# Normalisations ahead of attentions and experts: from VectorE to ScalarE, with a shift made by Pool

## The chip, the cores and the metric

One Trainium2 chip, all 8 cores. Each core computes 2 of the 16 sequences and holds all weights it needs; the cores do not talk to each other. The metric is the device time of the slowest core in microseconds (us).

## What is computed

Four residual layers, each a conditioned attention and a mixture of experts, on x of 16 x 128 tokens x 128 channels in float32. Ahead of every one of the eight parts stands a layer norm without weights:

```python
def _layernorm(x, axis=-1, eps=1e-05):
    m = jnp.mean(x, axis=axis, keepdims=True)
    v = jnp.var(x, axis=axis, keepdims=True)
    return (x - m) / jnp.sqrt(v + eps)
...
x = x + _L0_xcond_ref(ctx_1024, _layernorm(x, axis=-1), ...)   # attention in a window
x = x + _L0_ffn_ref(_layernorm(x, axis=-1), ...)               # 8 experts, gelu, top 2
x = x + _L1_xcond_ref(_layernorm(x, axis=-1), ctx_1024, ...)   # 16 heads, 120 keys
x = x + _L1_ffn_ref(_layernorm(x, axis=-1), ...)               # 16 gated experts and a shared one
x = x + _L2_xcond_ref(_layernorm(x, axis=-1), ctx_1024, ...)   # 16 heads
x = x + _L2_ffn_ref(_layernorm(x, axis=-1), ...)               # 8 experts, relu
x = x + _L3_xcond_ref(_layernorm(x, axis=-1), ctx_1024, ...)   # 16 heads
x = x + _L3_ffn_ref(_layernorm(x, axis=-1), ...)               # 8 experts, gelu
```

## The kernel before, in words

A core's two sequences are two groups g of 128 tokens, tokens on the partitions, x as a tile of 128 x 256. All experts of a layer are computed for all tokens and weighed by the routing. The two groups run against each other: while one group is in an attention, which is a chain of small steps, TensorE (PE) fills the time with experts of the other. Attentions are called by w and g, where w = 0, 1, 2 are those of layers 1, 2, 3 of the reference; expert layers are called by i = 0 to 3 and g.

Between an attention's end and the experts that follow it (and the other way round) stand the same steps. VectorE (DVE) adds the part's result to x (`project`, L1131, or `add_expert`, L1172), takes statistics (`heads_stats`, `experts_stats`, through `variance`, L1011 and L1014); Pool raises the variance to -0.5 (`heads_root`, `experts_root`, through `root`, L763); DVE applies (x - mean) * rstd (`heads_apply`, `experts_apply`, through `normalise`, L1020) into `xq` or `xa`; PE turns it (`heads_front`, L1309, `experts_front`, L1385); ScalarE (ACT) copies the turned tile out of PSUM (L893, L853); then come the queries, or the logits and the experts' first products. Pool's `heads_bias` (L775) waits for the applied tile, since it writes x. A normalisation of this kind runs 14 times: for 3 attentions and 4 expert layers, in 2 groups each. The first attention, over a window, normalises in another way and is not touched.

An expert is four products into one of two PSUM banks (`hidden`), an activation by ACT (`gelu`: four of 128 columns with a bias in layers 0 and 2, one of 512 columns in layer 3), and four products into the bank psY (`out`), which DVE adds to x, weighed (L1172). PE may go two experts ahead of ACT. The gated layer 1 has instead five steps (`swish`), each with a tanh by ACT (`gates`, L975) and two multiplications by DVE (L1195, L1203), and then weighing (`weigh`, L1211) and `down`.

Every engine runs its instructions in order, and waits are on semaphores. The order is set ahead of the run: `steps()` lists all steps with an engine, an assumed cost and what each comes after; `plan()` picks for each step in turn the engine's next by earliest start and a number out of the table `URGENCY`; `kept_warm` then fills PE's planned gaps with products of a zero tile (`still`). So a change of a cost, an engine or the table moves steps on all engines. Weights come in through the queue of SyncE, which the plan does not touch.

```python
            def normalise(kind, n, groups, src, dst, done):
                dve.wait_ge(s[f"{kind}_rstd"], n + 1)
                for g in groups:
                    last = dve.tensor_scalar(dst(g), src(g), mv[kind][:, g, 0:1], rstd[kind][:, g:g + 1], ALU.subtract, ALU.mult)
                last.then_inc(s[done], 1)
```

Of the kernel before, what the change touches and what calls it, by code (L numbers as in the profile page):

```python
# [256 lines left out]
def handover(a, b):  # L257
# [8 lines left out]
    ('pool', 'heads_root', 0, 1): 6, ('pool', 'heads_root', 1, 0): 19, ('pool', 'heads_root', 1, 1): 18, ('pool', 'heads_root', 2, 0): 16,
    ('pool', 'heads_root', 2, 1): 17, ('pool', 'key_bias', 0): 27, ('pool', 'key_bias', 1): 9, ('pool', 'key_bias', 2): 19,
    ('pool', 'keys', 0, 0): 14, ('pool', 'keys', 0, 1): 20, ('pool', 'keys', 0, 2): 6, ('pool', 'keys', 0, 3): 19, ('pool', 'keys', 1, 0): 24,
    ('pool', 'keys', 1, 1): 27, ('pool', 'keys', 1, 2): 21, ('pool', 'keys', 1, 3): 23, ('pool', 'keys', 2, 0): 7, ('pool', 'keys', 2, 1): 27,
    ('pool', 'keys', 2, 2): 12, ('pool', 'keys', 2, 3): 19, ('pool', 'pair_keys', 0): 23, ('pool', 'pair_keys', 2): 10,  # L270
    ('pool', 'pair_queries', 0): 3, ('pool', 'pair_queries', 1): 9, ('pool', 'pair_queries', 2): 22, ('pool', 'post_root', 0): 18,
    ('pool', 'post_root', 1): 14, ('pool', 'query_bias', 0): 23, ('pool', 'query_bias', 1): 23, ('pool', 'query_bias', 2): 29,
    ('pool', 'tau_of_rows'): 29, ('pool', 'weights', 0, 0): 14, ('pool', 'weights', 0, 1): 9, ('pool', 'weights', 1, 0): 7,
    ('pool', 'weights', 1, 1): 22, ('pool', 'weights', 2, 0): 4, ('pool', 'weights', 2, 1): 26, ('pool', 'weights', 3, 0): 22,
    ('pool', 'weights', 3, 1): 20, ('pool', 'window_root', 0): 9, ('pool', 'window_root', 1): 2, ('pool', 'zero_values'): 10,
    ('scalar', 'comb', 0, 0): 28, ('scalar', 'comb', 0, 1): 27, ('scalar', 'comb', 2, 0): 12, ('scalar', 'comb', 2, 1): 10,
    ('scalar', 'exp', 0, 0, 0): 4, ('scalar', 'exp', 0, 0, 1): 11, ('scalar', 'exp', 0, 1, 0): 12, ('scalar', 'exp', 0, 1, 1): 27,
    ('scalar', 'exp', 1, 0, 0): 9, ('scalar', 'exp', 1, 0, 1): 13, ('scalar', 'exp', 1, 1, 0): 7, ('scalar', 'exp', 1, 1, 1): 10,
    ('scalar', 'exp', 2, 0, 0): 21, ('scalar', 'exp', 2, 0, 1): 14, ('scalar', 'exp', 2, 1, 0): 15, ('scalar', 'exp', 2, 1, 1): 5,
    ('scalar', 'exp_table'): 18, ('scalar', 'experts_front', 0, 0): 4, ('scalar', 'experts_front', 0, 1): 19, ('scalar', 'experts_front', 1, 0): 10,  # L280
    ('scalar', 'experts_front', 1, 1): 9, ('scalar', 'experts_front', 2, 1): 22, ('scalar', 'experts_front', 3, 0): 23,
    ('scalar', 'experts_front', 3, 1): 22, ('scalar', 'gate', 0, 0): 28, ('scalar', 'gate', 0, 1): 17, ('scalar', 'gate', 1, 0): 17,
    ('scalar', 'gate', 1, 1): 10, ('scalar', 'gate', 2, 0): 21, ('scalar', 'gate', 2, 1): 14, ('scalar', 'gate', 3, 0): 22,
    ('scalar', 'gate', 3, 1): 11, ('scalar', 'gates', 0, 0): 26, ('scalar', 'gates', 0, 1): 0, ('scalar', 'gates', 0, 2): 9,
    ('scalar', 'gates', 0, 3): 28, ('scalar', 'gates', 0, 4): 16, ('scalar', 'gates', 1, 0): 28, ('scalar', 'gates', 1, 1): 12,
# [1299 lines left out]
```

## Time and profile before

| | |
|---|---|
| time, median of 3 runs | 173.23 us (173.21 to 173.46) |
| the profiled execution | 173.8 us |
| its span, slowest core (core 2) | 172.0 us; the cores lie between 170.0 and 172.0 |
| PE busy | 160.5 us (93%), 1852 instructions |
| DVE busy | 85.1 us (49%), 272 |
| ACT busy | 91.9 us (53%), 245 |
| Pool busy | 41.7 us (24%), 124 |
| granted TensorE clock | 1.0 in all 40 slices |
| weights read | 18.09 MB, the last of them issued at 54 us |

The profile is of one execution, on its slowest core, and all numbers of a trace below belong to that core unless another is named. An engine's busy time counts instructions that compute. Matmuls are pipelined and their ends are modelled, so PE's busy share says when it had work, not how fast it ran. A float32 product of 128 x 128 x 128 shows as two matmul records.

### The profile page before, as it was taken

What the parts mean: (1) busy time and instruction counts of PE and PEld (TensorE: products, weight loads), DVE (VectorE), ACT (ScalarE), POOL (GpSimd) and SP (SyncE); (2) the same over time, 40 slices, a digit from 0 to 9 for tenths busy, and PEclk for the clock granted to TensorE, in tenths of its full rate; (3) what the DMA queues carried; (4) which work ended last, traced back from release to release, by engine and by line L of the source; (5) the groups of instructions that cost most, each with busy time, mean ns of one, the idle gap of its engine ahead of it and who ended that gap; (6) DMA issues with size and microseconds to landing.
All of it is one profiled execution on the core that took longest, in us unless ns stands there. A gap on an engine that the chain in (4) does not pass through costs nothing.

```text
span 172.0 us, 4870 instructions; the slowest of 8 cores (170.0 to 172.0 us)
## 1 busy us (share of the span) xinstructions
PE 160.5 (93%) x1852; PEld 149.3 (87%) x1852; DVE 85.1 (49%) x272; ACT 91.9 (53%) x245; POOL 41.7 (24%) x124
## 2 busy tenths in 40 slices
PE   7988699999999788989999999999999999999993
PEld 7867599999989767778889999999988899999992
DVE  2983122547336986578765626334543462442111
ACT  2666576564898351324756454665656427724240
POOL 8224733540004730214066000330001500022000
PEclk9999999999999999999999999999999999999999
DMA  5899999799910998000000000000000000000000
GB/s 138 213 263 341 323 307 366 264 322 312 328 72 0 358 293 330 6 4 0 4 0 0 4 4 0 0 2 4 4 0 6 0 0 4 0 4 15 0 4 15
DMA packets 3942, 18.52 MB, mean 108 GB/s; under 512 B 704, under 2 KB 2128, under 8 KB 3152
## 3 DMA queue, kind: packets, MB, share of 16 engines
q1 hardware_dynamic: 3632, 17.97, 32.1%
q8 instruction: 15, 0.25, 0.6%
q10 hardware_dynamic: 288, 0.25, 0.5%
q14 instruction: 7, 0.06, 0.1%
HBM read 18.09 MB, written 0.13 MB: 106 GB/s over the span
## 4 chain that ended last, share of the span: by engine, by line
PE 70%; DVE 8%; DMA 6%; issue 5%; SPq 5%; ACT 4%; POOL 1%; ACTq 0%; DVEq 0%; POOLq 0%
PE psY L1230 27%; PE psH L1230 24%; PE psS L1230 16%; DMA moeA<-in_moe 6%; SPq L678 3%; PE psM L1230 1%; DVE m_pad L1110 1%; ACT hT L965 1%; DVE gated_h L1203 1%; DVE gated_h L1195 1%; ACT probs L914 1%; ACT L965 1%; PE psH L1462 1%; SPq L700 1%; ACT L914 1%
## 5 line engine op out<-in xcount | busy, mean ns | idle before, releaser
L965 ACT ACTIVATE hT<-psH,small 128x128 f32<-128x128 f32 x128 | 36.4, 370 | 26.0 <-PE psH L1230 20.1
L1230 PE MATMUL psY<-moeA,hT 128*128 128x128 f32 x256 | 36.0, 280 | 1.2 <-ACT hT L965 0.6
L1230 PE MATMUL psH<-xnT,moeA 128*128 128x128 f32 x256 | 34.2, 277 | 1.9 <-DMA moeA<-in_moe 1.5
L1230 PEld LDWEIGHTS psY<-moeA,hT 128*128 128x128 f32 x256 | 31.4, 191 | 3.0 <-ACT hT L965 1.1
L1230 PEld LDWEIGHTS psH<-xnT,moeA 128*128 128x128 f32 x256 | 31.3, 192 | 2.3 <-DMA moeA<-in_moe 1.8
L1172 DVE SCALAR_TENSOR_TENSOR x<-psY,comb,x 128x128 f32<-128x128 f32 x32 | 11.2, 349 | 26.8 <-PE psY L1230 24.2
L763 POOL TENSOR_TENSOR rstd_experts<-mv_experts,half 128x1 f32<-128x1 f32 x8 | 4.5, 558 | 65.2 <-DVE mv_experts L1014 65.2
L961 ACT ACTIVATE hT<-psH 128x512 f32<-128x512 f32 x16 | 9.6, 597 | 16.8 <-PE psH L1230 14.9
L1230 PE MATMUL psY<-moeB,hT 128*128 128x128 f32 x128 | 18.2, 280 | 0.0
L1230 PE MATMUL psH<-xnT,moeB 128*128 128x128 f32 x128 | 17.5, 277 | 0.0
L1230 PEld LDWEIGHTS psY<-moeB,hT 128*128 128x128 f32 x128 | 15.9, 191 | 0.6 <-ACT hT L965 0.2
L1230 PEld LDWEIGHTS psH<-xnT,moeB 128*128 128x128 f32 x128 | 15.8, 192 | 0.3 <-issue 0.2
L1110 DVE TENSOR_REDUCE m_pad<-psS 128x8 f32<-128x960 f32 x12 | 13.4, 1151 | 4.2 <-PE psS L1230 4.2
L914 ACT ACTIVATE probs<-psS 120x1024 f32<-120x1024 f32 x12 | 11.7, 1020 | 5.2 <-PE psS L1230 5.1
L1172 DVE SCALAR_TENSOR_TENSOR acc<-psY,comb,acc 128x128 f32<-128x128 f32 x14 | 4.9, 348 | 16.3 <-PE psY L1230 15.9
L1230 PE MATMUL psH<-xnT,gated_w 128*128 128x128 f32 x80 | 10.6, 282 | 1.7 <-DVE gated_h L1203 1.4
L1230 PEld LDWEIGHTS psH<-xnT,gated_w 128*128 128x128 f32 x80 | 9.5, 191 | 2.5 <-DVE gated_h L1203 1.9
L1230 PE MATMUL psH<-still 128*128 128x128 f32 x44 | 8.2, 341 | 1.0 <-DVE still L995 1.0
L1119 DVE RECIPROCAL rden<-psS 128x128 f32<-128x128 f32 x6 | 5.7, 956 | 6.3 <-PE psS L1230 6.3
L740 POOL TENSOR_TENSOR keys_of<-keys_of,keyrows 128x240 f32<-128x240 f32 x12 | 8.1, 695 | 2.9 <-ACT keys_of L905 2.9
L1230 PEld LDWEIGHTS psH<-still 128*128 128x128 f32 x44 | 7.4, 251 | 1.2 <-DVE still L995 1.0
L1230 PE MATMUL psS<-q_shift,keys_of 21*120 21x128 f32 x192 | 6.9, 280 | 0.3 <-DVE q_shift L1115 0.3
(172 smaller groups left out, 229.0 us busy)
## 6 DMA issues: line engine op xcount, KB each, us to landing
moeB<-in_moe SPq DMA_DIRECT2D x1, 4096.0 KB, 17.9
moeA<-in_moe SPq DMA_DIRECT2D x1, 4096.0 KB, 17.0
moeA<-in_moe SPq DMA_DIRECT2D x3, 1024.0 KB, 12.2
gated_w<-in_gated SPq DMA_DIRECT2D x1, 1920.0 KB, 19.9
heads<-in_heads SPq DMA_DIRECT2D x3, 516.0 KB, 13.9
moeA<-in_moe SPq DMA_DIRECT2D x2, 512.0 KB, 10.6
heads<-in_heads SPq DMA_DIRECT2D x3, 256.0 KB, 15.4
first<-in_first SPq DMA_DIRECT2D x1, 192.0 KB, 4.0
```

Of the source, the lines that this page charges most:

```text
L678: queue.dma_start(buf[:, lo:hi], t[name][:, lo:hi]).then_inc(s[done], 16)
L700: sp.dma_start(b2_0[0:E8, :], t["b2_0"]).then_inc(s["b2_in"], 16)
L740: pool.tensor_tensor(keys_of[w][:, cols], keys_of[w][:, cols], keyrows[:, 0:GK], ALU.add).then_inc(s["k_done"], 1)
L763: pool.tensor_tensor(rstd[kind][:, cols], mv[kind][:, cols, 1], half[:, cols], ALU.pow).then_inc(s[f"{kind}_rstd"], 1)
L914: act.activation(probs[:, n * 8 * P:(n + 1) * 8 * P], psS[0:KEYS, 2 * n:2 * n + 2, :].rearrange("p j c -> p (j c)"), ACT.Exp, scale=SCALE) ...
L961: act.activation(dst[:, :], bank, ACT.Gelu).then_inc(s["h_ready"], 1)
L965: last = act.activation(dst[:, cols], bank[:, cols], ACT.Relu if i == 2 else ACT.Gelu, bias=b1)
L1110: dve.reduce_max(m_rows, psS[:, rows_of, 0:NJ * KEYS].rearrange("p r (j k) -> p r j k", k=KEYS), AX_X).then_inc(s["max_ready"], 1)
L1119: dve.reciprocal(rden[:, :], ps_den).then_inc(s["rden_ready"], 1)
L1172: dve.scalar_tensor_tensor(acc_of(i, g), ps_y, comb[g][:, e:e + 1], xa[g][:, :] if i == 0 and e == 0 else acc_of(i, g), ALU.mult, ALU.add) ...
L1195: dve.scalar_tensor_tensor(gated_h[:, cols], silu[:, (n % 2) * 2 * P:(n % 2 + 1) * 2 * P], 1.0, psH[:, c % 2, 0:2 * P], ALU.add, ALU.mult) ...
L1230: return pe.matmul(o, l, r, start=start, stop=stop)
```

## The change

The norm is written as x * rstd + (-mean * rstd). Pool makes the second term, one number per token, in a tile `shift_heads` or `shift_experts`, right behind its power and after a wait for it. ACT applies the norm as an Identity activation with rstd as scale and the shift as bias, both per token, after a wait for the shift. DVE's `normalise` and the two steps that called it are gone. In `steps()` the two steps move to ACT, Pool's step costs 0.72 instead of 0.6, and all of the table `URGENCY` has other numbers.

```diff
-        root = add("pool", "heads_root", *a, cost=0.6, after=[stats])
-        ap = add("vector", "heads_apply", *a, cost=0.27, after=[root], rank=0)
+        root = add("pool", "heads_root", *a, cost=0.72, after=[stats])
+        ap = add("scalar", "heads_apply", *a, cost=0.25, after=[root], rank=0)
...
-        root = add("pool", "experts_root", *a, cost=0.6, after=[stats])
-        ap = add("vector", "experts_apply", *a, cost=0.26, after=[root], rank=1)
+        root = add("pool", "experts_root", *a, cost=0.72, after=[stats])
+        ap = add("scalar", "experts_apply", *a, cost=0.25, after=[root], rank=1)
...
 URGENCY = {
-    ('pool', 'experts_root', 0, 0): 4, ('pool', 'experts_root', 0, 1): 9, ('pool', 'experts_root', 1, 0): 28, ('pool', 'experts_root', 1, 1): 4,
...
+        shift_of = {k: sb(f"shift_{k}", [P, G]) for k in ("heads", "experts")}
...
+            def shifted(kind, n, g):
+                pool.wait_ge(s[f"{kind}_rstd"], n + 1)
+                pool.tensor_scalar(shift_of[kind][:, g:g + 1], mv[kind][:, g, 0:1], rstd[kind][:, g:g + 1], -1.0, ALU.mult, ALU.mult).then_inc(s[f"{kind}_shift"], 1)
+
             def heads_root(w, g):
                 root("heads", turn_a(w, g), slice(g, g + 1))
+                shifted("heads", turn_a(w, g), g)
...
             def experts_root(i, g):
                 root("experts", turn_f(i, g), slice(g, g + 1))
+                shifted("experts", turn_f(i, g), g)
...
+            def normalise(kind, n, g, dst, done):
+                act.wait_ge(s[f"{kind}_shift"], n + 1)
+                act.activation(dst, tok(x, g), ACT.Identity, bias=shift_of[kind][:, g:g + 1], scale=rstd[kind][:, g:g + 1]).then_inc(s[done], 1)
+
+            def heads_apply(w, g):
+                normalise("heads", turn_a(w, g), g, tok(xq, g), "xq_ready")
+
+            def experts_apply(i, g):
+                normalise("experts", turn_f(i, g), g, xa[g][:, :], "xn_ready")
...
-            def normalise(kind, n, groups, src, dst, done):
-                dve.wait_ge(s[f"{kind}_rstd"], n + 1)
-                for g in groups:
-                    last = dve.tensor_scalar(dst(g), src(g), mv[kind][:, g, 0:1], rstd[kind][:, g:g + 1], ALU.subtract, ALU.mult)
-                last.then_inc(s[done], 1)
```

The order moves with it. PE, from the product that ends attention (2,0) (`wo,attnT`) to the queries of (2,1); psH is a hidden product, psY one that sums an expert, moeB holds layer 2 and moeA layer 3. Before:

```order
173 L1230 MATMUL psS<-wo,attnT 128x128
174 L1230 MATMUL psY<-moeB,hT 128x128 x3
175 L1230 MATMUL psH<-xnT,moeB 128x128 x4
176 L1230 MATMUL psY<-moeB,hT 128x128 x3
177 L1385 MATMUL psM<-first,xa 128x128
178 L1230 MATMUL psY<-moeB,hT 128x128
179 L1230 MATMUL psH<-xnT,moeA 128x128
180 L1230 MATMUL psY<-moeB,hT 128x128 x4
181 L1230 MATMUL psH<-xnT,moeA 128x128 x7
182 L1230 MATMUL psM<-small,xnT 128x8
183 L1309 MATMUL psS<-first,xq 128x128
```

And with the change, from the row behind that product on:

```order
176 L1235 MATMUL psY<-moeB,hT 128x128 x4
177 L1235 MATMUL psH<-xnT,moeB 128x128 x3
178 L1235 MATMUL psY<-moeB,hT 128x128 x4
179 L1390 MATMUL psM<-first,xa 128x128
180 L1235 MATMUL psH<-xnT,moeB 128x128
181 L1235 MATMUL psY<-moeB,hT 128x128 x4
182 L1235 MATMUL psH<-xnT,moeA 128x128 x3
183 L1235 MATMUL psY<-moeB,hT 128x128 x4
184 L1235 MATMUL psH<-xnT,moeA 128x128 x5
185 L1235 MATMUL psM<-small,xnT 128x8
186 L1235 MATMUL psY<-moeA,hT 128x128 x2
187 L1314 MATMUL psS<-first,xq 128x128
```

Between the attention's end and the turned experts' norm now stand 11 products instead of 10; between the last sum of layer 2 (the last psY of moeB) and the turned heads' norm stand 5 hidden products, the logits and 2 sums instead of 7 hidden products and the logits.

ACT at the same place; probs is the attention's exp, hT a gelu or relu, th the gate of the routing, xnT and xqT the turned norms' copies. Before:

```order
91 L965 ACTIVATE hT<-psH,small 128x128 x8
92 L853 ACTIVATE xnT<-psM 128x128
93 L961 ACT_TABLE_LOAD
94 L961 ACTIVATE hT<-psH 128x512 x2
95 L932 ACTIVATE th<-gap 128x1
96 L893 ACTIVATE xqT<-psS,keyrows 128x128
97 L899 ACTIVATE q<-psS,q_bias 128x128
```

With the change:

```order
108 L982 ACTIVATE hT<-psH,small 128x128 x7
109 L934 ACTIVATE xa<-x,shift_experts,rstd_experts 128x128
110 L982 ACTIVATE hT<-psH,small 128x128
111 L860 ACTIVATE xnT<-psM 128x128
112 L982 ACTIVATE hT<-psH,small 128x128 x4
113 L978 ACT_TABLE_LOAD
114 L978 ACTIVATE hT<-psH 128x512
115 L949 ACTIVATE th<-gap 128x1
116 L934 ACTIVATE xq<-x,shift_heads,rstd_heads 128x128
117 L978 ACTIVATE hT<-psH 128x512
118 L900 ACTIVATE xqT<-psS,keyrows 128x128
119 L906 ACTIVATE q<-psS,q_bias 128x128
```

The experts' norm stands between two activations of one expert, the heads' norm behind the gate, and the copy of the turned heads' norm behind one more gelu.

DVE in the gated layer of group 0, beside the norm of attention (0,1); `gated_h<-silu,psH` and `gated_h<-gated_h,psH` are a step's two multiplications, lg, mx, gap and ix the routing. Before:

```order
95 L1195 SCALAR_TENSOR_TENSOR gated_h<-silu,psH 128x256
96 L1203 TENSOR_TENSOR gated_h<-gated_h,psH 128x256
97 L1195 SCALAR_TENSOR_TENSOR gated_h<-silu,psH 128x256
98 L1020 TENSOR_SCALAR xq<-x,mv_heads,rstd_heads 128x128
99 L1203 TENSOR_TENSOR gated_h<-gated_h,psH 128x256
100 L1148 COPY lg<-psM 128x17
101 L1149 MAX mx<-lg 128x8
102 L1150 TENSOR_TENSOR gap<-mx 128x1
103 L1153 MAX_INDEX ix<-mx,lg 128x8
```

With the change:

```order
91 L1153 COPY lg<-psM 128x17
92 L1154 MAX mx<-lg 128x8
93 L1155 TENSOR_TENSOR gap<-mx 128x1
94 L1200 SCALAR_TENSOR_TENSOR gated_h<-silu,psH 128x256
95 L1208 TENSOR_TENSOR gated_h<-gated_h,psH 128x256
96 L1158 MAX_INDEX ix<-mx,lg 128x8
97 L1200 SCALAR_TENSOR_TENSOR gated_h<-silu,psH 128x256
98 L1208 TENSOR_TENSOR gated_h<-gated_h,psH 128x256
```

The norm is gone from between the second step's multiplications, and the routing stands ahead of the first step. On PE the four sums of the group's last expert now stand ahead of the next attention's keys and values instead of between them, and on ACT the experts' norm, its turned copy and four activations for the keys stand ahead of the first tanh, where before two of those four stood ahead of the copy.

## Rows read from the trace of the kernel before

**Rows 1.** Busy time by stretch (us, then each engine's busy time and instructions).

```profile
19.16:54.00 34.84, 34.45 (x381) 32.88 (x382) 13.73 (x40) 24.06 (x71) 9.55 (x31) 1.00 0.79 265
54.00:89.60 35.60, 32.33 (x437) 28.28 (x435) 27.09 (x72) 16.08 (x38) 11.34 (x28) 1.00 0.34 120
89.60:131.40 41.80, 41.80 (x537) 39.45 (x536) 19.69 (x57) 23.71 (x77) 7.24 (x20) 1.00 0.01 2
131.40:168.46 37.06, 35.69 (x398) 34.37 (x398) 13.26 (x40) 16.95 (x28) 4.55 (x15) 1.00 0.01 3
```

The columns are PE, PE's weight loads, DVE, ACT and Pool, then granted clock, DMA share and GB/s.

**Rows 2.** Spans of the cores.

```profile
core 2: 172.0 us, clock 1.000
...
core 4: 170.0 us, clock 1.000
```

**Rows 3.** Timeline of PE: start, duration, in brackets the idle time before.

```profile
19.16 0.71 PE L1230 MATMUL psH<-xnT,moeA 128*128 128x128 f32 x4 [1.53 <-DMA moeA<-in_moe]
```

**Rows 4.** Timeline, all engines: the experts' norm of (3,0).

```profile
128.35 0.49 PE L1230 MATMUL psS<-wo,attnT 128*128 128x128 f32 x2
...
129.80 0.55 POOL L763 TENSOR_TENSOR rstd_experts<-mv_experts,half 128x1 f32<-128x1 f32 x1 [14.86 <-DVE mv_experts L1014]
...
130.46 0.35 DVE L1020 TENSOR_SCALAR xa<-x,mv_experts,rstd_experts 128x128 f32<-128x128 f32 x1 [0.50 <-POOL rstd_experts L763]
130.91 0.28 PE L1385 MATMUL psM<-first,xa 128*128 128x128 f32 x1
...
131.80 0.49 PE L1230 MATMUL psH<-xnT,moeA 128*128 128x128 f32 x2 [0.39 <-ACT xnT L853]
```

**Rows 5.** Groups by line: count, busy us, mean ns, idle before.

```profile
L794 POOL TENSOR_SCALAR oh<-first,ixf,w 128x8 f32<-128x8 f32 (+1 forms) x8 | 3.3, 412 | 0.8
L789 POOL TENSOR_SCALAR w<-th 128x1 f32<-128x1 f32 x8 | 1.5, 190 | 0.6 <-ACT th L932 0.5
...
L905 ACT ACTIVATE keys_of<-psS,k_bias,of_half 128x240 f32<-128x240 f32 x12 | 5.8, 550 | 1.9 <-PE psS L1230 1.8 <-POOL k_bias L826 0.2
L853 ACT ACTIVATE xnT<-psM 128x128 f32<-128x128 f32 x8 | 2.2, 281 | 3.7 <-PE psM L1385 3.7
L899 ACT ACTIVATE q<-psS,q_bias 128x128 f32<-128x128 f32 x6 | 2.2, 367 | 3.3 <-PE psS L1230 3.3
```

**Rows 6.** Chain that ended last: start, us, what (eight records are four products).

```profile
157.83 0.89 PE psY L1230 x8
```

**Rows 7.** Gated layer, group 0: timeline, and busy time as in rows 1.

```profile
57.92 1.16 PE L1230 MATMUL psH<-xnT,gated_w 128*128 128x128 f32 x8 [0.89 <-DVE gated_h L1203]
58.12 0.37 DVE L1020 TENSOR_SCALAR xq<-x,mv_heads,rstd_heads 128x128 f32<-128x128 f32 x1
...
65.02 1.16 PE L1230 MATMUL psY<-gated_w,gated_h 128*128 128x128 f32 x8 [0.88 <-DVE gated_h L1211]
...
54.20:67.80 13.60, 11.29 (x133) 9.87 (x133) 12.26 (x34) 5.40 (x16) 5.97 (x14) 1.00 0.86 303
```

**Rows 8.** Timeline near 88 us: Pool and DVE.

```profile
88.08 2.64 POOL L740 TENSOR_TENSOR keys_of<-keys_of,keyrows 128x240 f32<-128x240 f32 x4
88.15 0.71 DVE L1020 TENSOR_SCALAR xa<-x,mv_experts,rstd_experts 128x128 f32<-128x128 f32 x1 [0.38 <-POOL rstd_experts L763]
```

**Rows 9.** Timeline, all engines: the heads' norm of (2,1).

```profile
132.13 1.06 PE L1230 MATMUL psY<-moeB,hT 128*128 128x128 f32 x8
...
134.26 0.55 POOL L763 TENSOR_TENSOR rstd_heads<-mv_heads,half 128x1 f32<-128x1 f32 x1 [3.91 <-DVE mv_heads L1014]
134.58 0.29 PE L1230 MATMUL psM<-small,xnT 128*128 128x8 f32 x2
135.25 0.33 PE L1309 MATMUL psS<-first,xq 128*128 128x128 f32 x1 [0.38 <-DVE xq L1020]
135.78 0.20 ACT L932 ACTIVATE th<-gap 128x1 f32<-128x1 f32 x1 [0.40 <-DVE gap L1150]
```

More of the change, by code:

```diff
@@ L266 @@
[L266 to L285, printed above, removed]
@@ new lines @@
+    ('pool', 'pair_queries', 1): 21, ('pool', 'pair_queries', 2): 10, ('pool', 'post_root', 0): 17, ('pool', 'post_root', 1): 8,
+    ('pool', 'query_bias', 0): 18, ('pool', 'query_bias', 1): 26, ('pool', 'query_bias', 2): 3, ('pool', 'tau_of_rows'): 0,
+    ('pool', 'weights', 0, 0): 11, ('pool', 'weights', 0, 1): 20, ('pool', 'weights', 1, 0): 17, ('pool', 'weights', 1, 1): 17,
+    ('pool', 'weights', 2, 0): 16, ('pool', 'weights', 2, 1): 22, ('pool', 'weights', 3, 0): 27, ('pool', 'weights', 3, 1): 16,
@@ new lines @@
+    ('scalar', 'experts_front', 2, 0): 25, ('scalar', 'experts_front', 2, 1): 27, ('scalar', 'experts_front', 3, 0): 21,
+    ('scalar', 'experts_front', 3, 1): 16, ('scalar', 'gate', 0, 0): 10, ('scalar', 'gate', 0, 1): 20, ('scalar', 'gate', 1, 0): 10,
+    ('scalar', 'gate', 2, 0): 20, ('scalar', 'gate', 2, 1): 17, ('scalar', 'gate', 3, 0): 11, ('scalar', 'gate', 3, 1): 13,
+    ('scalar', 'gates', 0, 0): 11, ('scalar', 'gates', 0, 1): 14, ('scalar', 'gates', 0, 2): 14, ('scalar', 'gates', 0, 3): 1,
@@ new lines @@
+    ('tensor', 'hidden', 3, 1, 2): 0, ('tensor', 'hidden', 3, 1, 3): 10, ('tensor', 'hidden', 3, 1, 4): 13, ('tensor', 'hidden', 3, 1, 5): 19,
+    ('tensor', 'hidden', 3, 1, 6): 21, ('tensor', 'hidden', 3, 1, 7): 28, ('tensor', 'keys', 0): 29, ('tensor', 'keys', 1): 23,
+    ('tensor', 'keys', 2): 28, ('tensor', 'logits', 0, 0): 6, ('tensor', 'logits', 0, 1): 10, ('tensor', 'logits', 1, 0): 10,
+    ('tensor', 'logits', 1, 1): 13, ('tensor', 'logits', 2, 0): 2, ('tensor', 'logits', 2, 1): 2, ('tensor', 'logits', 3, 0): 27,
@@ new lines @@
+    ('tensor', 'logits', 3, 1): 9, ('tensor', 'maxima', 0, 0): 24, ('tensor', 'maxima', 0, 1): 9, ('tensor', 'maxima', 1, 0): 19,
+    ('tensor', 'maxima', 1, 1): 23, ('tensor', 'maxima', 2, 0): 7, ('tensor', 'maxima', 2, 1): 17, ('tensor', 'out', 0, 0, 0): 5,
+    ('tensor', 'out', 0, 0, 1): 24, ('tensor', 'out', 0, 0, 2): 19, ('tensor', 'out', 0, 0, 3): 3, ('tensor', 'out', 0, 0, 4): 10,
+    ('tensor', 'out', 0, 0, 5): 17, ('tensor', 'out', 0, 0, 6): 21, ('tensor', 'out', 0, 0, 7): 10, ('tensor', 'out', 0, 1, 0): 8,
@@ new lines @@
+    ('tensor', 'scores', 1, 1): 2, ('tensor', 'scores', 2, 0): 8, ('tensor', 'scores', 2, 1): 14, ('tensor', 'shift', 0, 0): 4,
+    ('tensor', 'shift', 0, 1): 15, ('tensor', 'shift', 1, 0): 8, ('tensor', 'shift', 1, 1): 16, ('tensor', 'shift', 2, 0): 12,
+    ('tensor', 'shift', 2, 1): 5, ('tensor', 'swish', 0, 0): 19, ('tensor', 'swish', 0, 1): 29, ('tensor', 'swish', 0, 2): 26,
+    ('tensor', 'swish', 0, 3): 21, ('tensor', 'swish', 0, 4): 25, ('tensor', 'swish', 1, 0): 12, ('tensor', 'swish', 1, 1): 12,
@@ new lines @@
+    ('vector', 'route', 2, 1): 12, ('vector', 'route', 3, 0): 8, ('vector', 'route', 3, 1): 10, ('vector', 'shift', 0, 0): 17,
+    ('vector', 'shift', 0, 1): 23, ('vector', 'shift', 1, 0): 8, ('vector', 'shift', 1, 1): 6, ('vector', 'shift', 2, 0): 28,
+    ('vector', 'shift', 2, 1): 13, ('vector', 'silu', 0, 0): 4, ('vector', 'silu', 0, 1): 27, ('vector', 'silu', 0, 2): 21,
+    ('vector', 'silu', 0, 4): 26, ('vector', 'silu', 1, 0): 1, ('vector', 'silu', 1, 1): 26, ('vector', 'silu', 1, 2): 24,
@@ L410 @@
+    ('vector', 'window_tables'): 4,
 }
@@ L978, in _ @@
                   "window_align": window_align, "window_values": window_values, "window_tanh": window_tanh, "gelu_table": gelu_table, "exp_table": exp_table,
-                  "heads_front": heads_front, "keys": keys, "queries": queries, "exp": exp, "experts_front": experts_front,
+                  "heads_front": heads_front, "keys": keys, "queries": queries, "exp": exp, "experts_front": experts_front, "heads_apply": heads_apply, "experts_apply": experts_apply,
                   "gate": gate, "comb": comb_turned, "spread": spread_comb, "gelu": gelu, "gates": gates}
```

260 lines of the change are left out of this document (126 added, 134 removed).

## The prediction

> **What bounds the kernel now.** (w,g) names a layer and one of its two groups of tokens. I read the busy time by stretch first [rows 1]. The reader is to see that TensorE (PE) works all but 0.4 us of the 34.84 us after 19.16, all of the 41.80 us from 89.6 to 131.4, and all but 1.4 us of the 37 us after that; only from 54 to 89.6 does it stand for 3.3 us of 35.6. VectorE (DVE) and ScalarE (ACT) work 13 to 27 us in these stretches. So the time is PE's work plus PE's waits, and a change to DVE, ACT or Pool counts only where it makes such a wait longer or shorter. Next come the spans of the cores [rows 2] and PE's last wait for weights [rows 3]: the slowest core stands 1.53 us at 19.16 for the third expert's weights, so what comes later by less than that ahead of it is free there.
>
> **What each normalisation costs, before and after.** There are 14: six ahead of attentions, eight ahead of experts. Rows 4 show one, the experts' of layer 3, group 0: the product that ends the attention starts at 128.35, DVE adds it to x and takes the statistics, Pool's power ends at 130.35 (129.80 + 0.55), DVE applies at 130.46, and PE turns the result at 130.91. From the power's end to PE this is 0.11 + 0.35 + 0.10 = 0.56 us, and from the product's start to the power's end 2.00.
>
> After the change, Pool multiplies mean by rstd after its power, and ACT applies. Neither instruction is in this trace. Pool's step is 128x1, one pointer and one constant: nearest are 190 ns (two constants, 128x1) and 412 ns (two pointers, 128x8) [rows 5]; I take 0.28, between them. ACT's step is Identity over 128 columns with bias and scale as pointers: an Identity of that size with one pointer took 367 ns, a copy with none 281 (its group of xnT), and one with both pointers over 240 columns 550 [rows 5]. A second pointer should cost what the first did, so 367 + 86 = about 0.46, bounded by 0.37 and 0.55. With three hops at the 0.10 of rows 4 (power to shift, shift to ACT, ACT to PE) the way is 0.10 + 0.28 + 0.10 + 0.46 + 0.10 = 1.04 us: **0.48 us longer per normalisation**, from 0.30 with the low prices to 0.69 with the high ones. DVE loses 14 x about 0.37 = 5.1 us of work, ACT gains 6.4, Pool 3.9. The Identity loads no table: L899 and L905 run it beside gelu and exp, and the program has eight table loads before and after.
>
> What the 0.48 costs depends on how many products PE has between the end of x and the turned norm, and the new order changes that. Four products take 0.89 [rows 6], one 0.22.
>
> **Up to 54 us: 0.** Group 0's first norm comes 0.48 later; the 1.53 of [rows 3] hides it on the slowest core. On a core without that wait it would count, but such a core has up to 2.0 us less span [rows 2]. Bounds 0 and +0.4.
>
> **54 to 72 us: -0.2.** Here DVE is the limit: busy 12.26 of 13.60 us, and PE waits 0.89 and 0.88 us for its results [rows 7]. The attention's norm (0.37 at 58.12) stands between two steps of the gated experts, and it leaves. The new order also moves the last expert's sum ahead of the next keys, so DVE's chain of normalisations starts some 0.85 us earlier against PE. Against that, ACT now has the experts' norm, then both pairs of keys (four of 0.55), ahead of the first gate, and must stand until Pool's shift is there; the first gated step then comes after the keys, where before half the keys went first and nothing stood. In the order I reckon the chain to come out 0.2 ahead: the 0.37 that DVE drops less what ACT holds up. Bounds: -1.2 (two thirds of PE's two waits, 1.8 us) and +0.4 (no relief, and the later norm in full).
>
> **72 to 131 us and 148 to 153 us: +0.3 in all.** The same sum as below at the heads' norm of (2,0), the experts' of (2,1) and (3,1): PE has 11, 13 and 12 products to lay over ways of 2.8 to 3.0 us, that is 2.5, 2.9 and 2.7 us. Waits of 0.3, 0.1 and 0.3 come out; I take half, since PE's changes of shape fill some of it (the 11 products of rows 4 took 2.56, not 2.45). Bounds 0 and +0.8. At 88 us a price falls away as well: DVE's apply took 0.71 there while Pool added keys, against 0.35 elsewhere [rows 8], and ACT takes it over. PE stood only briefly there, and ACT must now slip the norm between two pairs of keys, so I set this at zero. The Trainium skill (SBUF — State Buffer, the section on the shared port of VectorE and GpSimd) says that VectorE's fast copies and tensor_scalars and GpSimd lock one another out for a whole instruction while ScalarE waits for nobody; that agrees with the 0.71 and would make each such meeting a gain of 0.36, but only one of 14 applies shows it, so the sum would be lower by 0.3 at most.
>
> **131 to 137 us: +0.7.** (3,0): 2.00 + 1.04 = 3.04 us from the product's start, over 12 products (2.7, with changes of shape 2.8): a wait of 0.25. Before, PE waited 0.39 one step later, for the copied norm [rows 4]; now five products (1.1 us) stand there, so that wait goes: -0.14. (2,1): before, the last product of layer 2 ended at 133.02 (132.13 + 0.89), the power at 134.81, and PE waited 0.38 for the apply [rows 9]. After, the way is 1.79 + 1.04 = 2.83, and ACT has the gate of (3,0) ahead of the apply: the gate starts 1.20 after the logits (135.78 against 134.58 [rows 9]), the logits come five products (1.1) after the sum, so at 2.3, and the apply ends near 2.9, PE starts at 3.0. PE has seven products and the logits, 1.8 us. The wait is 1.2 in place of 0.38: +0.8. The turned norm's copy then stands behind a gelu of 0.6: up to +0.1. Sum 0.7 or a little more; bounds +0.2 and +1.0.
>
> **Sum:** 0 - 0.2 + 0.3 + 0.7 = +0.8 us. The profiled execution took 173.8 (span 172.0, 1.8 around it), so it would be 174.6; it lies 0.6 above the median of the runs shown, 173.23, so I forecast a median of **174.0 us**.
>
> **Rivals.** (1) *DVE's relief wins* (faster). Place: the gated stage, 54 to 68. Price: two thirds of PE's two waits there, -1.2, with +0.2 at (2,1) and +0.1 for the rest: 172.3. It decides if the first wait of 0.89 falls under 0.3. For it: DVE at 90% [rows 7], a norm of 0.37 out of its chain, keys moved behind the sum. Against it: ACT's norm and keys stand ahead of the first gate. The Trainium skill (ScalarE: Activation LUTs, the rules for kernel authors) speaks the other way, for additions and multiplications on VectorE; the 0.35 against 0.46 above agrees with that, and it is the forecast's side.
> (2) *The fillers cover it* (no change). The new order puts one or two more products ahead of most norms, 0.2 to 0.4 us, near the 0.48. If that covers all but (2,1), and (2,1) comes at +0.4 against -0.4 in the gated stage: 173.2. Against it: (2,1) has no more products ahead of it than before.
> (3) *ACT stands in line* (slower still). ACT runs in order; a norm that waits for Pool holds the gelus behind it, and PE waits for gelus within two experts. In 19 to 54 ACT is busy 24 of 35 us, so a lost 0.2 at five of the eight experts' norms gives another +1.0: 175.0. Against it: most norms stand behind a gelu that ends as late as the shift.
>
> **How the numbers follow.** Forecast 0.45, (1) 0.25, (2) 0.20, (3) 0.10. About 0.2%, 0.35 us, is what a measurement can tell from no change. Faster by more: 0.25; within: 0.20; slower: 0.55. All low bounds at once would be 172.2 (0 - 1.2 + 0 + 0.2), all high ones 175.8; they hardly fall together, so the range is 172.4 to 175.0, which takes in most of (1), all of (2) and part of (3). The likeliest case's own range is 173.5 to 174.9.
>
> **What would show it.** Right: PE's wait for the turned heads' norm near 135 grows from 0.38 to about 1.2; the waits near 57.9 and 65 change by less than 0.4 in sum; the apply takes 0.44 to 0.48 on ACT and the shift 0.2 to 0.4 on Pool; no added table load. Wrong: PE's waits from 54 to 68 fall below 1.2 in sum, or the wait near 135 stays under 0.6, or the apply is much off 0.46.

## The result, and the profile after

The changed kernel took 174.86 us (median of 5, 174.43 to 175.52), the kernel before, in the same session, 173.46 (173.21 to 173.9): ratio 1.0081, 95% interval 1.0057 to 1.0105. That is +1.4 us where +0.8 was forecast; 174.0 had been put against a median of 173.23.

The stretches of [rows 1] in the changed kernel, its slowest core (1), same columns:

```profile
19.16:54.00 34.84, 33.64 (x373) 31.78 (x371) 14.03 (x40) 24.79 (x74) 10.01 (x34) 1.00 0.79 263
54.00:89.60 35.60, 32.96 (x442) 28.97 (x441) 25.41 (x69) 18.61 (x44) 12.93 (x32) 1.00 0.35 120
89.60:131.40 41.80, 41.46 (x533) 38.93 (x532) 18.44 (x51) 25.67 (x82) 7.84 (x24) 1.00 0.01 2
131.40:168.46 37.06, 36.09 (x401) 34.48 (x399) 12.41 (x38) 17.57 (x30) 5.02 (x17) 1.00 0.01 3
```

The reader sees DVE lose and ACT and Pool gain, and that PE, which stood for nothing from 89.6 to 131.4, now stands for 0.3 us there. Next the added instructions, a group each (count, then shortest, median and longest in ns):

```profile
L771 POOL TENSOR_SCALAR shift_heads<-mv_heads,rstd_heads x6: 259/259/265, 35.5 to 135.2; 128x1 f32<-128x1 f32 x6
L934 ACT ACTIVATE xa<-x,shift_experts,rstd_experts x8: 482/493/541, 12.8 to 152.1; 128x128 f32<-128x128 f32 x8
L934 ACT ACTIVATE xq<-x,shift_heads,rstd_heads x6: 493/500/517, 35.8 to 135.5; 128x128 f32<-128x128 f32 x6
```

So the shift takes 0.26 us and the apply 0.49 to 0.50 (forecast 0.28 and 0.46). The Trainium skill (ScalarE: Activation LUTs, What ACT_TABLE_LOAD costs) has 186 ns and 0.833 ns for each element, and some 93 ns more for each operand of one number per partition; worked out for 128 elements and two such operands, an estimate of 479 ns, and the trace agrees within 5%.

The experts' norm of (3,0), timeline of core 3; [rows 4] has it before:

```profile
127.71 0.55 POOL L764 TENSOR_TENSOR rstd_experts<-mv_experts,half 128x1 f32<-128x1 f32 x1 [13.05 <-DVE mv_experts L1031]
128.36 0.26 POOL L771 TENSOR_SCALAR shift_experts<-mv_experts,rstd_experts 128x1 f32<-128x1 f32 x1
128.66 0.49 ACT L934 ACTIVATE xa<-x,shift_experts,rstd_experts 128x128 f32<-128x128 f32 x1
129.20 0.33 PE L1390 MATMUL psM<-first,xa 128*128 128x128 f32 x1
```

From the power's end (128.26) to PE are 0.94 us, against 0.56 in [rows 4]; the hops are 0.10, 0.04 and 0.05. On the median of the cores it is 0.94 or 0.95 us at 7 of the 14 norms, and at 10 of them PE takes the norm 0.05 us behind the apply, with nothing to spare (the ends of matmuls are modelled, so a short wait of PE need not show as one). The norm of (2,1), slowest core ([rows 9] before):

```profile
134.57 0.55 POOL L764 TENSOR_TENSOR rstd_heads<-mv_heads,half 128x1 f32<-128x1 f32 x1 [5.21 <-DVE mv_heads L1031]
135.21 0.26 POOL L771 TENSOR_SCALAR shift_heads<-mv_heads,rstd_heads 128x1 f32<-128x1 f32 x1
135.35 0.20 ACT L949 ACTIVATE th<-gap 128x1 f32<-128x1 f32 x1 [1.02 <-DVE gap L1155]
135.51 0.49 ACT L934 ACTIVATE xq<-x,shift_heads,rstd_heads 128x128 f32<-128x128 f32 x1
136.06 0.33 PE L1314 MATMUL psS<-first,xq 128*128 128x128 f32 x1 [0.79 <-ACT xq L934]
```

PE's wait is 0.79 where it was 0.38. And PE in the gated layer, group 0, in place of the waits of 0.89 and 0.88 [rows 7]:

```profile
55.31 0.37 PE L1235 MATMUL psM<-small,xnT 128*128 128x17 f32 x2 [0.23 <-ACT xnT L860]
...
57.83 0.33 PE L1314 MATMUL psS<-first,xq 128*128 128x128 f32 x1 [0.27 <-ACT xq L934]
...
62.15 0.63 PE L1467 MATMUL psH<-first,spread 128*128 128x128 f32 x4 [0.38 <-ACT spread L860]
...
65.66 0.63 PE L1467 MATMUL psH<-first,spread 128*128 128x128 f32 x4 [0.55 <-DVE gated_h L1208]
```

**A yardstick finer than the times.** The first statistics of an experts' norm (their `BATCH_NORM_AGGREGATE`) begin 10.7 to 13.8 us after a core's first instruction, as the tables of the start arrive, and in most executions some cores wait for weights after that. Counted from those statistics, on the core of each run that comes out shortest (the profile shows no wait for weights on any of these), PE's end repeats within 0.01 us in the two profiles of either kernel. Before (core 4) and after (core 3):

```profile
11.03 0.20 DVE L1014 BATCH_NORM_AGGREGATE mv_experts<-stats_experts 128x2 f32<-128x9 f32 x1
...
166.51 1.13 PE L1230 MATMUL psY<-moeA,hT 128*128 128x128 f32 x8 [0.59 <-DVE x L1172]
```

```profile
11.47 0.20 DVE L1031 BATCH_NORM_AGGREGATE mv_experts<-stats_experts 128x2 f32<-128x9 f32 x1
...
168.14 1.13 PE L1235 MATMUL psY<-moeA,hT 128*128 128x128 f32 x8 [0.59 <-DVE x L1177]
```

166.51 + 1.13 - 11.03 = 156.61 us before, 157.80 after: **+1.19**. I call this PE's end. (The expectations quote the median of the cores instead: 156.93, 157.85 and 156.88 for before, after and order_alone. In the profile of before, four of the eight cores have waits for weights.)

### The profile page after: what moved, and what is told of

The parts are those of the page before. It is cut to its first block, busy times and chain, and to the rows that moved or that the text cites. A ratio compares the mean times of both kernels' runs of the same rounds, so it can differ in the third digit from the quotient of the medians.

```text
span 172.7 us, 4893 instructions; the slowest of 8 cores (171.3 to 172.7 us)
## 1 busy us (share of the span) xinstructions
PE 162.3 (94%) x1858; PEld 150.5 (87%) x1858; DVE 81.1 (47%) x258; ACT 97.5 (56%) x259; POOL 45.2 (26%) x138
## 4 chain that ended last, share of the span: by engine, by line
PE 68%; ACT 7%; DVE 7%; DMA 7%; SPq 5%; issue 4%; POOL 0%; ACTq 0%; DVEq 0%; POOLq 0%
PE psY L1235 25%; PE psH L1235 25%; PE psS L1235 14%; DMA moeA<-in_moe 7%; SPq L679 3%; DVE m_pad L1118 2%; ACT hT L982 2%; ACT keys_of L912 1%; ACT probs L921 1%; DVE gated_h L1200 1%; DVE gated_h L1208 1%; DVE x L1177 1%; PE psS L1314 1%; ACT L982 1%; DVE gated_h L1216 1%
## 5 line engine op out<-in xcount | busy, mean ns | idle before, releaser
L1235 PE MATMUL psH<-xnT,moeB 128*128 128x128 f32 x128 | 18.2, 278 | 0.1
L1235 PE MATMUL psH<-still 128*128 128x128 f32 x50 | 9.4, 333 | 1.0 <-DVE still L1012 1.0
L1235 PEld LDWEIGHTS psH<-still 128*128 128x128 f32 x50 | 8.3, 244 | 1.2 <-DVE still L1012 1.0
L764 POOL TENSOR_TENSOR rstd_heads<-mv_heads,half 128x1 f32<-128x1 f32 x6 | 3.3, 555 | 17.0 <-DVE mv_heads L1031 17.0
```

The lines of the kernel that those rows point to most:

```text
L764: pool.tensor_tensor(rstd[kind][:, cols], mv[kind][:, cols, 1], half[:, cols], ALU.pow).then_inc(s[f"{kind}_rstd"], 1)
L1235: return pe.matmul(o, l, r, start=start, stop=stop)
```

## The experiments

All ratios are to the kernel before, timed beside each run.

```
run            ratio (95% interval)        PE's end   to before
before_again   0.9999 (0.9983 to 1.0015)   156.60     -0.01
after_again    1.0090 (1.0063 to 1.0118)   157.80     +1.19
order_alone    1.0015 (0.9996 to 1.0034)   156.70     +0.09
act_load       1.0059 (1.0035 to 1.0083)   157.39     +0.78
centred        1.0067 (1.0043 to 1.0092)   157.99     +1.38
two_on_dve     1.0063 (1.0044 to 1.0082)   157.14     +0.53
longer_way     1.0221 (1.0198 to 1.0244)   159.78     +3.17
engine_alone   1.0477 (1.0441 to 1.0512)   162.98     +6.37
engine_placed  1.0287 (1.0264 to 1.0310)   161.15     +4.54
one_on_act     0.9958 (0.9943 to 0.9974)   155.93     -0.68
one_on_act_b   0.9990 (0.9980 to 1.0001)   156.29     -0.32
one_on_pool    0.9989 (0.9967 to 1.0010)   155.99     -0.62
```

The runs on the changed order have the same steps on PE, so they compare stage by stage: start of a row of PE less the first statistics, same cores as above.

```
                        after   order_alone act_load longer_way centred one_on_act
first hidden product     2.92      2.70       2.79      3.00      3.03     2.69
turned norm (0,1)       45.63     45.38      45.48     46.17     46.00    45.51
scores (0,1)            54.02     54.21      54.31     54.56     54.20    53.62
first product, layer 2  76.87     76.66      76.77     77.95     76.99    76.06
maxima (1,1)            82.31     81.86      82.22     83.39     82.33    81.27
maxima (2,0)           104.87    104.15     104.51    106.40    104.75   103.56
turned norm (2,1)      123.86    122.84     123.21    125.62    124.14   122.07
maxima (2,1)           126.02    125.00     125.69    127.77    126.30   124.23
PE's end               157.80    156.70     157.39    159.78    157.99   155.93
```

One caution goes with both tables. In order_alone, two_on_dve, one_on_act and one_on_pool the first hidden product starts at 2.69 or 2.70 on the cores whose statistics begin at 12.9 us or later, and at 2.78 to 2.82 on the others; the shortest core is one of the late ones. In the traces of the changed kernel and of act_load no core is that late. On the best of the other cores PE's end is 156.82, 157.27, 156.07 and 156.08 in these four runs, so up to 0.14 us of a difference to another run is the core's and not the kernel's. Where that matters both figures are given.

**Order or engine?** order_alone keeps the changed order and gives the 14 applies back to DVE, without Pool's shift:

```diff
+    for key in [k for k in todo if k[1] in ("heads_apply", "experts_apply") and True]:
...
+        order["scalar"].remove(key[1:])
...
+        order["vector"].insert(behind[0], key[1:])
...
-                shifted("heads", turn_a(w, g), g)
...
-                shifted("experts", turn_f(i, g), g)
```

> The changed kernel with its order kept step for step on TensorE, ScalarE and Pool, but the 14 normalisations back on VectorE and Pool's shifts gone. My theory: the longer way of each normalisation (power to turned norm 0.56 us before, about 1.06 now) is what costs, where TensorE has no product to lay over it. Then this order with the short way gives back all of the 1.4 us and perhaps more, since the new order has more products ahead of most norms: 173.0 to 173.7, ratio to the kernel before 0.997 to 1.002, and TensorE's wait of 0.79 for the turned heads' norm near 136 falls under 0.4. Rival, the order: the changed order itself costs (it was made for other prices); then the time stays near 174.9, ratio 1.006 to 1.010. Rival, ScalarE: its 14 added instructions hold up gelus and exps; then this kernel is as fast as by my theory, and the run with Pool's second shift tells the two apart.

PE's end fell by 1.10 us (0.98 on a core like that of the changed kernel), close to that of the kernel before. The order by itself costs 0.09 to 0.21; moving the applies costs 0.98 to 1.10. By stage: 0.14 to 0.25 up to the turned norm of (0,1), nearly all of it at the first norm; from there to its scores, in the gated layer, a gain (8.39 us against 8.83, 0.44 less); 0.64 from those to the maxima of (1,1), 0.27 to those of (2,0), 0.30 to the turned norm of (2,1), 0.08 behind it.

engine_alone is the other half: the order of the kernel before, only the applies moved.

> The kernel before with its order kept step for step on TensorE, Pool and the rest of VectorE and ScalarE, and only the 14 normalisations made as the change makes them (shift by Pool, apply by ScalarE, put where ScalarE's plan has time). My theory: 0.5 us longer at each norm whose cover is short; this order has one or two products fewer ahead of most norms than the changed one, so it costs more than the change did: +1.4 to +3.0 us, ratio 1.008 to 1.017. Rival, the order: the move of the engine costs nothing, ratio 0.998 to 1.003. Rival, VectorE's relief in the gated layer is worth more than I think: ratio under 1.004 and TensorE's two waits near 58 and 65 fall together by over 0.6.

It cost 6.37 us, more than any theory had, and by the times 4.8%, about 8 us: core 1, which the table has, is one of two (1 and 4) whose granted clock stayed at 1.00 at the place shown next, while on the other six it fell behind that place, and there PE's end lies at 164.47 to 165.62. ACT's timeline, core 0, with PE's next rows, shows the worst place:

```profile
136.93 0.49 ACT L939 ACTIVATE xq<-x,shift_heads,rstd_heads 128x128 f32<-128x128 f32 x1 [3.66 <-POOL shift_heads L776]
137.45 1.28 ACT L983 ACT_TABLE_LOAD   x1
137.48 0.33 PE L1331 MATMUL psS<-first,xq 128*128 128x128 f32 x1 [0.89 <-ACT xq L939]
...
139.39 1.52 PE L1252 MATMUL psH<-xnT,moeA 128*128 128x128 f32 x8 [1.58 <-ACT hT L983]
```

ACT stood 3.66 us for the shift with a table load and two gelus behind it in line; then PE stood 1.58 for a gelu. engine_placed moves that one apply behind the two gelus.

```diff
+        order["scalar"].insert(order["scalar"].index(("gate", 3, 0)) if key[1:] == ("heads_apply", 2, 1) else behind[0], key[1:])
```

> The run engine_alone again (order of the kernel before, all 14 normalisations made by Pool and ScalarE), with one step moved: on ScalarE the apply of (2,1) stands ahead of the gate of (3,0), behind the two first gelus of layer 3, and no longer ahead of them. There ScalarE stood 3.66 us for Pool's shift with those gelus behind it, and TensorE lost 3.4 us more than the kernel before between the turned norm of (2,1) and its first scores. Theory: that one place was a queue on ScalarE, the rest (4.3 us over 13 norms) is the longer way, which this order's products do not cover: 4.3 + 0.5 to 0.9 us over the kernel before, ratio 1.025 to 1.033. Rival: the queue on ScalarE is everywhere, and the one move gives back less than 1 us: ratio over 1.040. Rival: all of it came from that place: ratio under 1.012.

The one place was worth 1.8 us; 4.54 are left, 0.1 to 0.8 at each of ten of the 14 norms. With the changed order 1.19 are left, so it buys back 3.4 of 4.5 us. That its added products ahead of the norms do this is argued, not shown: the changed order also has other places for the applies on ACT, and those of engine_placed were set by a simple rule.

**Length of the way, or ACT's work?** longer_way has Pool make every shift twice, the first into a spare tile:

```diff
+                pool.tensor_scalar(twice[kind][:, n:n + 1], mv[kind][:, g, 0:1], rstd[kind][:, g:g + 1], -1.0, ALU.mult, ALU.mult)
```

> The changed kernel, with Pool making each shift twice (the first into a spare tile), so that every norm's way is longer by one small Pool instruction, 0.15 to 0.26 us, and ScalarE, VectorE and TensorE have the same work in the same order. My theory: the change's 0.5 us per norm cost about 1.1 at TensorE's end, so 0.2 more costs 0.4 to 0.8 (cover is used up, so up to 14 x 0.2 = 2.8 at the most): ratio to the kernel before 1.010 to 1.013. Rival, ScalarE's added work is what costs: Pool has time to spare, so nothing changes, ratio 1.008.

Core 7 at (3,0):

```profile
129.65 0.55 POOL L765 TENSOR_TENSOR rstd_experts<-mv_experts,half 128x1 f32<-128x1 f32 x1 [13.05 <-DVE mv_experts L1033]
130.29 0.27 POOL L772 TENSOR_SCALAR twice_experts<-mv_experts,rstd_experts 128x1 f32<-128x1 f32 x1
130.53 0.27 POOL L773 TENSOR_SCALAR shift_experts<-mv_experts,rstd_experts 128x1 f32<-128x1 f32 x1
130.82 0.49 ACT L936 ACTIVATE xa<-x,shift_experts,rstd_experts 128x128 f32<-128x128 f32 x1 [0.27 <-POOL shift_experts L773]
131.37 0.33 PE L1392 MATMUL psM<-first,xa 128*128 128x128 f32 x1
```

The way grew from 0.95 to 1.17, and 14 times 0.23 = 3.2 us cost 1.98 at PE's end, more than I expected. So in the changed order the cover is used up: some three fifths of each further tenth shows. ACT stands for the later shift with its other work behind it, so this price holds that wait too.

act_load tests the rival: order_alone with 14 Identity instructions on ACT in the places of the applies, reading constants, awaited by nobody.

```diff
+                act.activation(spare[:, m * P:(m + 1) * P], tok(first, 0), ACT.Identity, bias=first[:, 0:1], scale=first[:, 1:2])
```

> The run order_alone (the changed order, all 14 applies on VectorE) with 14 Identity instructions of the same size and form added on ScalarE, in the very places where the change has its applies; they read constants, wait for nothing, and nobody reads what they write. So ScalarE has the change's 7 us of added work without its waits, and every norm has the short way. Theory, the length of the way: up to 0.3 us over order_alone (counted from the first statistics to TensorE's end 156.9 to 157.2), ratio 1.001 to 1.003. Rival, ScalarE's work: the 0.97 us between order_alone and the changed kernel come back here, 157.6 or more, ratio 1.006 or more.

0.57 to 0.69 us over order_alone, between the two forecasts. Most of it falls at two places: 0.23 to 0.36 up to the maxima of (1,1), and 0.32 between the turned norm and the maxima of (2,1), where the added instruction delays a gelu that stands ahead of the copy of the turned norm. So ACT's added work counts too, which I had put at 0.3 at most. In the changed kernel the apply is late enough at (2,1) to leave nothing more behind it (2.16 us there, as in order_alone), so the two costs don't simply add.

centred shortens the way the other way round: DVE subtracts the mean while Pool makes its power, ACT only scales.

```diff
-                act.activation(dst, tok(x, g), ACT.Identity, bias=shift_of[kind][:, g:g + 1], scale=rstd[kind][:, g:g + 1]).then_inc(s[done], 1)
...
+                act.activation(dst, dst, ACT.Identity, scale=rstd[kind][:, g:g + 1]).then_inc(s[done], 1)
...
+                dve.tensor_scalar(xa[g][:, :], tok(x, g), mv["experts"][:, g, 0:1], None, ALU.subtract).then_inc(s["experts_centred"], 1)
```

> The changed kernel with the same 14 applies on ScalarE in the same places, but without Pool's shift: VectorE subtracts the mean right behind the statistics, while Pool makes its power, and ScalarE only multiplies by rstd (one pointer). The way from the power to the turned norm is then about 0.10 + 0.37 + 0.10 = 0.57 us, as in the kernel before, while ScalarE keeps its 14 instructions and VectorE is not relieved. Theory, the length of the way: the cost of the change goes, 0.5 to 1.0 us under the changed kernel, ratio 1.001 to 1.004 (VectorE's 0.3 us in the gated layer come back on top, so not all). Rival, ScalarE's added work and its queue: the ratio stays at 1.007 to 1.010.

Inconclusive for the way: nothing came back. The experts' norms of (1,0) and (1,1) now end 0.36 and 0.63 us ahead of PE, but other losses took the place. ACT starts the first apply 0.76 behind its power (DVE in order_alone 0.47); at (2,1) the gate stands ahead of the apply and PE waits 0.63; and a sum on DVE starts late, shown here on core 2:

```profile
129.78 0.27 PE L1389 MATMUL psM<-first,xa 128*128 128x128 f32 x1
...
130.40 0.35 DVE L1176 SCALAR_TENSOR_TENSOR x<-psY,comb,x 128x128 f32<-128x128 f32 x1 [1.72 <-issue]
130.89 0.57 PE L1234 MATMUL psY<-moeB,hT 128*128 128x128 f32 x3 [0.61 <-DVE x L1176]
```

It starts 0.61 to 0.62 behind psM on every core where it was 0.20 in the changed kernel, and the profile names no releaser. Why stays open. So the engine's cost of about 1 us is shown; how it divides between the longer way and ACT's added work is not: each of longer_way and act_load shows that its part counts.

**Which norms?** two_on_dve gives back two of 14, that of (0,0) ahead of the first experts and that of (2,1) (the same insertion as above, for these two).

> The changed kernel, with two of the 14 normalisations back on VectorE: that ahead of the first experts and that ahead of the attention (2,1), the order otherwise kept. My theory puts 0.38 at the first (the first expert's product starts that much later on the median core) and 0.5 to 0.6 at the second (the wait of 0.79 near 136): 0.7 to 1.0 us come back, ratio to the kernel before 1.002 to 1.004. If the cost is spread over all 14 norms, two of them give back 0.2 us: ratio 1.007. If the first is hidden behind the wait for weights, as the prediction had it, 0.5 come back.

0.11 to 0.22 came back at the first and 0.43 at the second, 0.53 to 0.66 in all by the trace, a little under the expectation; by the times less, 0.3 to 0.5. The first was not hidden.

**The one norm that should move.** one_on_act leaves only the norm of (0,1) on ACT.

```diff
+                if (w, g) == (0, 1):
+                    shifted("heads", turn_a(w, g), g)
```

> The run order_alone (the changed order, applies on VectorE) with a single norm, that of the attention (0,1) in the gated layer, on ScalarE with Pool's shift, as the change has it. Between that norm and the first scores of the attention the change was 0.43 us faster than order_alone in the same order, so VectorE's relief is worth that there. Theory: the relief comes from this one norm: 0.3 to 0.45 us under order_alone, counted from the first statistics 156.4 to 156.6 at TensorE's end instead of 156.88, ratio to the kernel before 0.997 to 1.000: the best of the versions so far. Rival: the relief came from the other moved norms around it (experts of (1,0)), then no gain: 1.000 to 1.003.

It is 0.77 us under order_alone and **0.42% faster than the kernel before**, the best of all. In order_alone (core 5) the place looks like this:

```profile
56.66 0.69 POOL L746 TENSOR_TENSOR keys_of<-keys_of,keyrows 128x240 f32<-128x240 f32 x1
56.73 0.70 DVE L1039 TENSOR_SCALAR xq<-x,mv_heads,rstd_heads 128x128 f32<-128x128 f32 x1 [0.21 <-POOL rstd_heads L769]
...
57.49 0.33 PE L1327 MATMUL psS<-first,xq 128*128 128x128 f32 x1 [0.45 <-DVE xq L1039]
...
58.27 1.16 PE L1248 MATMUL psH<-xnT,gated_w 128*128 128x128 f32 x8 [0.46 <-DVE gated_h L1221]
```

DVE's apply takes 0.70 beside Pool's addition of keys, as in [rows 8], and a gated step behind it is late, so that PE waits twice. In one_on_act:

```profile
57.29 0.69 POOL L746 TENSOR_TENSOR keys_of<-keys_of,keyrows 128x240 f32<-128x240 f32 x1
57.37 0.50 ACT L939 ACTIVATE xq<-x,shift_heads,rstd_heads 128x128 f32<-128x128 f32 x1 [0.20 <-POOL shift_heads L776]
...
57.91 0.33 PE L1329 MATMUL psS<-first,xq 128*128 128x128 f32 x1 [0.59 <-ACT xq L939]
...
58.08 1.06 PE L1250 MATMUL psH<-xnT,gated_w 128*128 128x128 f32 x8
```

Beside the same addition ACT's apply takes 0.50, PE waits 0.14 longer for it, and the second wait is gone. The Trainium skill (Perfetto Trace Analysis, Optimizing Scalar/DVE Operations) says that work may move from VectorE to ScalarE where VectorE is saturated; here that held for this norm, while all 14 moved together cost time.

one_on_act_b does the same in the order of the kernel before.

> The kernel before with only the norm of the attention (0,1) on ScalarE and Pool's shift for it; the order else kept. In the kernel before that apply stands on VectorE between the two multiplications of a gated step, TensorE waits 0.88 us for VectorE at 65. Theory, VectorE's relief: 0.2 to 0.4 us faster, ratio 0.9975 to 0.999. Rival, the longer way of that norm costs as much as the relief gives, as its apply on ScalarE stands between two tanhs ahead of a gated step: 0.999 to 1.003.

0.32 by the trace, as expected; by the times the interval reaches no change. In that order Pool's addition of keys is more than half over when DVE's apply begins:

```profile
57.71 0.69 POOL L740 TENSOR_TENSOR keys_of<-keys_of,keyrows 128x240 f32<-128x240 f32 x1
```

The apply began at 58.12 and took 0.37 [rows 7], so there was less to win. one_on_pool lets Pool apply that norm itself.

> The run one_on_act with the one moved norm, that of the attention (0,1), applied by Pool itself behind its power instead of by ScalarE: VectorE is relieved of it all the same, and the way has no shift and no change of engine before the apply. Pool's apply should take 0.45 to 0.7 us (its addition of 128 x 128 takes 0.46), so the turned norm starts 0.55 to 0.8 us behind the power instead of 1.05 to 1.2. Theory, relief and length of way both count: TensorE's wait of 0.59 for that norm falls to 0.2 to 0.4, 0.1 to 0.4 us under one_on_act, ratio 0.993 to 0.996. Rival, the next wait (0.38 and 0.54 for the spread and the weighing) takes it up: as one_on_act, 0.995 to 0.997. Rival: VectorE's steps beside Pool's apply get slower and the relief is lost: 0.998 to 1.002.

Pool's apply took 0.81 us, more than I had bounded, so PE's wait stayed at 0.61, and the trace is that of one_on_act within 0.06. By the times it is no better than the kernel before; that 0.3% between two runs of equal traces, timed in different sessions, is not explained. For one_on_act trace (0.54 to 0.68 us under the kernel before) and times (0.7 us) agree.

**Controls.**

> The changed kernel itself, unaltered, timed beside the two others on the same chip. The trace puts 0.92 us between it and the kernel before, counted from the first statistics of the experts' norm to TensorE's end, the times 1.40. If the remaining 0.5 is how the first 12 us fell out in those runs (arrival of the first tables), the ratio comes out lower this time, 1.004 to 1.007; if it belongs to the change, it is 1.008 or more again.

> The kernel before itself, unaltered, timed against itself, as a measure of what the comparison alone can show. In two of three sessions every kernel, of either order, came out about 0.3% slower than its trace says (first statistics to TensorE's end, against 156.93 in the trace of before): the changed kernel +0.92 us by the trace and +1.40 to +1.55 by the times. If that 0.3% belongs to the comparison, the ratio is 1.002 to 1.004 here; if it belongs to the changed kernels, 0.999 to 1.001, and the trace of this second profile again has 156.9.

Both traces repeat to 0.01 us, and both ratios lie where they should, so the cost is the change's own. About half of the gap of 0.5 us between trace and times came from my yardstick: the median of the cores of before holds waits for weights. With the undisturbed core the trace has 1.19 us, 0.7%, inside both intervals.

## Why the prediction was nearly right, step by step

The kind of the change's effect was right, and its size lay inside the range, 0.14 us under its upper end; one term failed. Stages of equal work, after against before, by the yardstick of PE's end (the misses, 0.33 + 0.14 + 0.11 - 0.13 - 0.06, make up the 0.39 between 0.8 and 1.19):

- **Up to 54 us: forecast 0, measured +0.33** at the first hidden product (2.92 against 2.59); 0.11 to 0.22 of it from the engine, the rest from the order (2.70 or 2.81 in order_alone). This is the step that failed. It rested on the wait of 1.53 [rows 3] hiding a later start on the slowest core. Which core waits for weights differs from one execution to the next, and in the changed kernel's two profiles such a wait is named on one core of 16 (0.66 us); the others pay in full, as the prediction had said of "a core without that wait".
- **54 to 72: forecast -0.2, measured -0.06** at the maxima of (1,0): the engine's relief of 0.24 less 0.17 that the order costs there. In place of the two waits stand 0.27 and 0.55, 0.95 less in sum, not less than 0.4 as I had written; with the waits of 0.23 for ACT's xnT and 0.38 for its spread beside them PE stands 1.43 us, above the 1.2 that would have spoken against the forecast.
- **72 to 131: forecast +0.3, measured +0.41** at the turned norm of (3,0), after 0.89 for four products that it has not yet done; from the maxima of (1,1) to those of (2,0) alone it is +0.43, where 0.3 had been reckoned and half taken. **131 to 137: forecast +0.7, measured +0.57** at the maxima of (2,1); the wait came to 0.79, not 1.2. Counted from 133.31, where the product behind layer 2's last sum starts, PE took the norm at 2.75, not 3.0, as the gate ended (135.55) 0.08 us behind the shift (135.47) and the hops were 0.05, not 0.10; and PE's products and logits lasted 1.96, not 1.8. The rest: -0.06.
- **Prices**: 0.26 for 0.28, 0.50 for 0.46 (a little over the 0.44 to 0.48 that was to show it right), way 0.95 for 1.04, since the three hops took 0.19 in sum, not 0.30. ACT's rows show eight table loads, as before.
- **88 us, set at zero**: after less before is +0.24 at layer 2's first product and +0.26 at the end of attention (1,0), so zero held.
- **Rival 1** (DVE's relief) had the right place and a third of the size: 0.44 for 1.2, or 0.77 where that norm moves alone (one_on_act). Its sign came, a first wait of 0.27 that is under 0.3, and the kernel was slower all the same, so the sign could not decide. **Rival 2** (fillers): the order covers 3.4 of 4.5 us, not all. **Rival 3** (ACT in line) is real: the apply that waited ahead of two gelus cost 1.8 in engine_alone's one place. Apart from such waits ACT's added work cost 0.57 to 0.69 in act_load, and the forecast had no term for it beyond (2,1).

## What to carry to other kernels

When PE is full, an apply's engine is chosen norm by norm: count what stands between the statistics and PE's use of the norm, and move it only where that ends a wait of PE for the engine it leaves. A longer way must be paid with products placed ahead of it, and once these are used up each further tenth shows. In-order engines add a second price: an apply that waits holds all behind it (1.8 us at one place of engine_alone), so place it by when its input is ready.
